# Latent attention in another order: keys ahead of the contexts, values ahead of the scores, the output product last

## The edit

TensorE's order from the query product on becomes: latent transposed, keys, contexts, contexts transposed, values of image 1, values of image 0, scores, output product. The output product is written to columns of the key banks (p45) that the keys leave free. The keys rotate in buffers of their own (r3, r4). VectorE takes the latent's norm ahead of the queries' rotation, the keys' first multiplication behind the queries', the scaling of the contexts ahead of the sum of the rotated queries, and the softmax ahead of the residual sum and its norm; the normalising of T moves to the head of the next step. ScalarE copies both halves of the transposed contexts; VectorE copied one of them before. GpSimd's two last operations change places.

```diff
...
-            ckn=(PAIR, 64), ckT=(64, PADDED + 15), r1=(128, 6, PAIR), r2=(128, 6, PAIR), qT=(128, 6, 128), kT=(128, 6, PAIR),
+            ckn=(PAIR, 64), ckT=(64, PADDED + 15), r1=(128, 6, PAIR), r2=(128, 6, PAIR), r3=(128, 6, PAIR), r4=(128, 6, PAIR), qT=(128, 6, 128), kT=(128, 6, PAIR),
...
+        wo_ps = p["p45"][0:PAIR, 512 - WIDTH:512]
...
                     pe.wait_ge(s["PT0"], A - 1)
                     pe.wait_ge(s["PT1"], A - 1)
                     pe.transpose(ck_ps, b["ckn"][:], keep["ident"][0:PAIR, 0:PAIR]).then_inc(s["ck_ps"], 1)
+                    pe.wait_ge(s["ckT"], A)
+                    pe.wait_ge(s["rk1"], A - 1)
+                    pe.wait_ge(s["sk"], A - 1)
+                    pe.wait_ge(s["hb"], A - 1)
+                    rotary(b["wk"], p["p45"], of_keys).then_inc(s["k_ps"], 1)
                 if B is not None:
                     pe.wait_ge(s["imm"], 1)
                     pe.wait_ge(s["PT0"], B)
...
                                 mm = pe.matmul(ps[64 * im:64 * im + 64, i * HD0:(i + 1) * HD0],
                                                b["PT"][rows, im, i, :], b["V"][rows, im, i, :], start=True, stop=True)
                     mm.then_inc(s["ctx_ps"], 1)
-                if A is not None:
-                    pe.wait_ge(s["ckT"], A)
-                    pe.wait_ge(s["rk1"], A - 1)
-                    pe.wait_ge(s["sk"], A - 1)
-                    rotary(b["wk"], p["p45"], of_keys).then_inc(s["k_ps"], 1)
-                if B is not None:
                     pe.wait_ge(s["C0"], B)
                     pe.wait_ge(s["C1"], B)
                     for j in range(6):
...
                     pe.wait_ge(s["imm"], 1)
                     pe.wait_ge(s["C1"], A - 1)
                     values(1, p["p1"], s["v1_ps"])
-                if B is not None:
-                    pe.wait_ge(s["CT0"], B)
-                    pe.wait_ge(s["CT1"], B)
-                    for j in range(6):
-                        mm = pe.matmul(p["p0"][0:PAIR, 0:WIDTH], b["CT"][:, j, :], b["wo"][:, j, :], start=j == 0, stop=j == 5)
-                    mm.then_inc(s["wo_ps"], 1)
-                if A is not None:
-
+                    pe.wait_ge(s["imm"], 1)
+                    pe.wait_ge(s["C0"], A - 1)
+                    values(0, p["p0"], s["v0_ps"])
                     pe.wait_ge(s["imm"], 1)
                     pe.wait_ge(s["qT"], A)
                     pe.wait_ge(s["kT"], A)
-                    pe.wait_ge(s["CT1"], A - 1)
-                    pe.wait_ge(s["CT0"], A - 1)
+                    pe.wait_ge(s["CT"], A - 1)
                     for im in range(2):
                         for a in range(2):
                             for i in range(NI):
...
                                                b["qT"][rows, i, PATCHES * im:PATCHES * im + SLOT], b["kT"][rows, i, PATCHES * im:PATCHES * (im + 1)],
                                                start=True, stop=True)
                     mm.then_inc(s["s_ps"], 1)
-                    pe.wait_ge(s["imm"], 1)
-                    pe.wait_ge(s["y"], A - 1)
-                    values(0, p["p0"], s["v0_ps"])
+                if B is not None:
+                    pe.wait_ge(s["CT"], B)
+                    for j in range(6):
+                        mm = pe.matmul(wo_ps, b["CT"][:, j, :], b["wo"][:, j, :], start=j == 0, stop=j == 5)
+                    mm.then_inc(s["wo_ps"], 1)
             steps(pe, step)
...
                     dve.wait_ge(s["conv"], A)
                     dve.wait_ge(s["hb"], A - 1)
                     dve.tensor_tensor(b["hs"][:], p["p1"][0:PAIR, 0:WIDTH], b["posb"][:], ALU.add).then_inc(s["h"], 1)
+                if T is not None:
+                    dve.wait_ge(s["rstd2"], T)
+                    dve.wait_ge(s["X"], T - 1)
+                    dve.wait_ge(s["stored"], (T - 1) * 16)
+                    dve.wait_ge(s["again"], (T - 1) * 16)
+                    dve.tensor_scalar(b["xn"][:], b["y"][:], b["mv2"][:, 0:1], b["rstd2"][:], ALU.subtract, ALU.mult).then_inc(s["xn"], 1)
                 if B is not None:
                     dve.wait_ge(s["pt1_ps"], B)
                     dve.tensor_copy(b["PT"][:, 1, :, :], p["p67"][:, 512:512 + NI * SLOT].rearrange("p (i r) -> p i r", i=NI)).then_inc(s["PT1"], 1)
...
                     dve.wait_ge(s["rstd"], A)
                     dve.tensor_scalar(b["ckn"][:], ckv_ps, b["mv"][:, 0:1], b["rstd"][:], ALU.subtract, ALU.mult).then_inc(s["ckn"], 1)
+                    dve.wait_ge(s["ck_ps"], A)
+                    dve.tensor_scalar(b["ckT"][:, 0:PAIR], ck_ps, b["lng"][:], b["lnb"][:], ALU.mult, ALU.add).then_inc(s["ckT"], 1)
                     dve.wait_ge(s["q_ps"], A)
                     dve.tensor_tensor(six(b["r1"][:]), turned(p["p23"][:]), cos, ALU.mult).then_inc(s["rq1"], 1)
-                    dve.wait_ge(s["ck_ps"], A)
-                    dve.tensor_scalar(b["ckT"][:, 0:PAIR], ck_ps, b["lng"][:], b["lnb"][:], ALU.mult, ALU.add).then_inc(s["ckT"], 1)
+                    dve.wait_ge(s["k_ps"], A)
+                    dve.tensor_tensor(six(b["r3"][:]), turned(p["p45"][:]), cos, ALU.mult).then_inc(s["rk1"], 1)
                     dve.wait_ge(s["sq"], A)
                     dve.tensor_tensor(six(b["r2"][:]), six(b["qs"][:]), sin, ALU.mult).then_inc(s["rq2"], 1)
-                    dve.wait_ge(s["rq1"], A)
-                    dve.wait_ge(s["rq2"], A)
-                    dve.tensor_tensor(b["qT"][:, :, 0:PAIR], b["r1"][:], b["r2"][:], ALU.add).then_inc(s["qT"], 1)
                 if B is not None:
                     dve.wait_ge(s["ctx_ps"], B)
                     dve.wait_ge(s["rz"], B)
...
                         dve.tensor_tensor(b["C"][:, :, a, :], ps[:, 0:NI * HD0].rearrange("p (i d) -> p i d", i=NI),
                                           b["rz"][:, a, :].unsqueeze(2).to_broadcast([128, NI, HD0]), ALU.mult).then_inc(sem, 1)
                 if A is not None:
-                    dve.wait_ge(s["k_ps"], A)
-                    dve.wait_ge(s["qT"], A)
-                    dve.tensor_tensor(six(b["r1"][:]), turned(p["p45"][:]), cos, ALU.mult).then_inc(s["rk1"], 1)
-                if B is not None:
-                    dve.wait_ge(s["ct_ps"], B)
-                    dve.tensor_copy(packed(b["CT"][:, 3:6, :]), slots(p["p67"][:, 512:512 + 384], 3)).then_inc(s["CT1"], 1)
-                if A is not None:
+                    dve.wait_ge(s["rq1"], A)
+                    dve.wait_ge(s["rq2"], A)
+                    dve.tensor_tensor(b["qT"][:, :, 0:PAIR], b["r1"][:], b["r2"][:], ALU.add).then_inc(s["qT"], 1)
                     dve.wait_ge(s["sk"], A)
-                    dve.tensor_tensor(six(b["r2"][:]), six(b["ks"][:]), sin, ALU.mult).then_inc(s["rk2"], 1)
+                    dve.tensor_tensor(six(b["r4"][:]), six(b["ks"][:]), sin, ALU.mult).then_inc(s["rk2"], 1)
                     dve.wait_ge(s["rk1"], A)
                     dve.wait_ge(s["rk2"], A)
-                    dve.tensor_tensor(b["kT"][:], b["r1"][:], b["r2"][:], ALU.add).then_inc(s["kT"], 1)
+                    dve.tensor_tensor(b["kT"][:], b["r3"][:], b["r4"][:], ALU.add).then_inc(s["kT"], 1)
+                    dve.wait_ge(s["s_ps"], A)
+                    dve.tensor_tensor(b["E"][:], heads_of(p["p67"][:]), mask, ALU.add).then_inc(s["masked"], 1)
+                    dve.wait_ge(s["masked"], A)
+                    dve.tensor_reduce(b["mx"][:], b["E"][:], AX.X, ALU.max).then_inc(s["mx"], 1)
+                    dve.wait_ge(s["mx"], A)
+                    dve.tensor_tensor(b["E"][:], b["E"][:], b["mx"][:].unsqueeze(3).to_broadcast([128, 2, NI, PATCHES]), ALU.subtract).then_inc(s["shifted"], 1)
                 if B is not None:
                     dve.wait_ge(s["wo_ps"], B)
                     dve.wait_ge(s["hb"], B)
-                    dve.tensor_tensor(b["y"][:], p["p0"][0:PAIR, 0:WIDTH], b["hb"][:], ALU.add).then_inc(s["y"], 1)
+                    dve.tensor_tensor(b["y"][:], wo_ps, b["hb"][:], ALU.add).then_inc(s["y"], 1)
                     dve.wait_ge(s["y"], B)
                     dve.bn_stats(b["st2"][:], b["y"][:]).then_inc(s["st2"], 1)
                     dve.wait_ge(s["imm"], 1)
...
                     dve.bn_aggr(b["mv2"][:], b["st2"][:]).then_inc(s["mv2"], 1)
                     dve.wait_ge(s["mv2"], B)
                     dve.tensor_scalar(b["ve2"][:], b["mv2"][:, 1:2], 1e-5, None, ALU.add).then_inc(s["ve2"], 1)
-                if A is not None:
-
-                    dve.wait_ge(s["s_ps"], A)
-                    dve.tensor_tensor(b["E"][:], heads_of(p["p67"][:]), mask, ALU.add).then_inc(s["masked"], 1)
-                    dve.wait_ge(s["masked"], A)
-                    dve.tensor_reduce(b["mx"][:], b["E"][:], AX.X, ALU.max).then_inc(s["mx"], 1)
-                    dve.wait_ge(s["mx"], A)
-                    dve.tensor_tensor(b["E"][:], b["E"][:], b["mx"][:].unsqueeze(3).to_broadcast([128, 2, NI, PATCHES]), ALU.subtract).then_inc(s["shifted"], 1)
```

(18 more changed lines are left out.)

## What the kernel has to compute

```python
q = (x @ Wq).reshape(b, t, H, D).transpose(0, 2, 1, 3)
ckv = x @ Wdown                                  # 64 wide
ckv = (ckv - mu) * rsqrt(var + 1e-05) * ln_g + ln_b
kv = (ckv @ Wup).reshape(b, t, 2, H, D)
k, v = kv[:, :, 0], kv[:, :, 1]                  # heads to the front
q, k = _apply_rope(q, cos, sin), _apply_rope(k, cos, sin)
wei = softmax(where(causal, q @ k.T * D ** -0.5, -inf))
out = (wei @ v).reshape(b, t, H * D) @ Wo + bo
h = _layernorm(h + out)
```

## Where the time went without the edit

| | |
|---|---|
| time, median of 3 executions | 5423.31 us (5417.52 to 5424.22) |
| the profiled execution: time, span | 5428.21 us, 5426.4 us |
| TensorE matmuls busy | 4358.4 us (80%) |
| VectorE busy | 2447.3 us (45%) |
| ScalarE busy | 1784.6 us (33%) |
| GpSimd busy | 1985.0 us (37%) |
| embedding product (L198), first and last start | 20.9 us, 769.1 us |

### One profiled run, no edit

One profiled execution on the slowest core, in us unless ns is written; L12 is line 12 of the kernel. 1 busy time (PEld: TensorE's weight loads), 2 busy tenths in 40 slices (PEclk: granted clock), 3 DMA queues, 4 the chain that ended last, 5 costly groups with the idle time before them and its releaser, 6 DMA issues. The chain is left out here.

```text
span 5426.4 us, 95520 instructions
## 1 busy us (share of the span) xinstructions
PE 4358.4 (80%) x32090; PEld 3582.8 (66%) x32090; DVE 2447.3 (45%) x5962; ACT 1784.6 (33%) x4803; POOL 1985.0 (37%) x2093
## 2 busy tenths in 40 slices
PE   7888877979999996007888888898888888895881
PEld 5767767977888885005666666676666666675881
DVE  4555545752222222335663366625663366524113
ACT  2333333431122221004443344424443344421330
POOL 0000004552222223764554355534553355531115
PEclk8888888999999998556778877796778877795995
DMA  1000000006666664220000000000000000002552
GB/s 36 16 16 18 18 11 19 0 19 201 204 209 213 211 204 138 51 45 1 0 0 8 10 0 0 0 7 10 0 0 7 10 0 0 0 0 89 171 171 73
DMA packets 113904, 296.66 MB, mean 55 GB/s; under 512 B 31946, under 2 KB 55530, under 8 KB 113714
## 3 DMA queue, kind: packets, MB, share of 16 engines
q1 hardware_dynamic: 83458, 243.82, 13.7%
q0 software_dynamic: 30384, 52.05, 4.5%
HBM read 262.29 MB, written 33.48 MB: 55 GB/s over the span
## 5 line engine op out<-in xcount | busy, mean ns | idle before, releaser
L806 DVE TENSOR_TENSOR ex_inter<-ex_gu,ex_sg 116x192 f32<-116x192 f32 x512 | 150.5, 352 | 682.6 <-ACT ex_sg L767 682.6
L683 POOL DMA_INDIRECT ex_xe<-x_rows,ex_ids x192 | 191.7, 999 | 686.3 <-PE ex_pT L695 622.8
L710 PE MATMUL ex_gu<-ex_xT,ex_wgu 128*116 128x192 f32 x2048 | 367.1, 333 | 15.6 <-DVE ex_xT L800 13.1
L710 PEld LDWEIGHTS ex_gu<-ex_xT,ex_wgu 128*116 128x116 f32 x2048 | 328.3, 180 | 52.1 <-issue 51.2
L1405 POOL TENSOR_TENSOR ba_cd<-ba_cT,ba_own 96x588 f32<-96x588 f32 x256 | 337.8, 1338 | 10.0
L1069 PE MATMUL ba_p<-ba_kd,ba_qT 96*64 96x294 f32 x1024 | 224.9, 571 | 133.4 <-issue 105.0
L1394 POOL TENSOR_TENSOR ba_E<-ba_E,ba_eye 128x588 f32<-128x588 f32 x128 | 178.6, 1396 | 410.3 <-ACT ba_E L1346 410.3
L767 ACT ACTIVATE ex_sg<-ex_gu 116x192 f32<-116x192 f32 x512 | 127.8, 336 | 514.9 <-PE ex_gu L715 514.9
L1238 DVE TENSOR_TENSOR ba_kd<-ba_kT,ba_own 96x588 f32<-96x588 f32 (+1 forms) x256 | 241.6, 982 | 109.5 <-ACT ba_kT L1318 109.5
L1124 PEld LDWEIGHTS ba_p<-ba_V,ba_PT 128*64 128x64 f32 x3072 | 243.8, 184 | 47.3 <-issue 35.7
L1157 PE MATMUL ba_p<-keep_XT,lw_wi 97*128 (+3 forms) x768 | 271.5, 510 | 2.1 <-issue 2.1
(11 more groups left out here) (303 smaller groups left out, 10393.7 us busy)
## 6 DMA issues: line engine op xcount, KB each, us to landing
ex_wgu<-wgu SPq DMA_DIRECT2D x128, 696.0 KB, 5.7
ex_wdn<-wdn SPq DMA_DIRECT2D x64, 768.0 KB, 4.7
mx_cur<-wa SPq DMA_DIRECT2D x57, 675.0 KB, 4.2
slot_out<-ex_ys SPq DMA_DIRECT2D x64, 288.0 KB, 4.8
la_xp<-xp SPq DMA_DIRECT2D x32, 294.0 KB, 2.9
moe_out<-mx_ob SPq DMA_DIRECT2D x57, 96.0 KB, 4.1
mx_w<-w SPq DMA_DIRECT2D x1, 4608.0 KB, 14.1
slot_token<-rt_token,rt_into POOLq DMA_INDIRECT x192, 2.1
```

The lines of the kernel that those rows point to most:

```text
L683: pool.indirect_dma_start(b["xe"][:, i % 2, c, :], None, d["x_flat"], bass.IndirectOffsetOnAxis(ap=ids[:, 3 * i + c:3 * i + c + 1], axis=0 ...
L710: pe.matmul(bank[half][f], w[:, at:at + FC], x[:, 0, :], start=half == 0, stop=False)
L806: dve.tensor_tensor(b["inter"][:, at, f, :], p["gu"][0:FC, 512 * f + CAP:512 * f + 2 * CAP], b["sg"][:, f, :], ALU.mult).then_inc(inter[f], 1)
```

## Timing with the edit

Run time went up by 0.67%.

The kernel after takes 5460.81 us (median of 4 executions, 5451.15 to 5462.58) against 5423.77 us before: the ratio is 1.0067 with a 95% interval of 1.0049 to 1.0084, so it is slower by 37 us. The profiled execution took 5451.15 us, with a span of 5449.4 us.

A forecast was written before the change was run, and what follows sets the result against it. TensorE was taken to bound the opening block's 32 turns of 23.90 us; 1.1 us of waits and 3 us of clock saved make 4.1 us a turn, 131 us in all, 5292 us. Predicted 5300 us, range 5268 to 5392.

The forecast's parts named there:

- the forecast's sum for a kept clock: Opening block, 32 turns: 1.1 us of waits and 3 us of clock saved, 4.1 us a turn, 131 us in all, 5292 us.
- The wait for the scaled contexts: TensorE's longest wait in an opening-block turn, 2.09 us before; about 1.2 us was to be left.
- the one ahead of the keys: New TensorE wait of the keys' product for ckT in each opening-block turn, forecast at some 0.5 us.
- the one for the transposed contexts: TensorE's wait of 0.71 us a turn, forecast to go because both value products now cover the copy.
- the output product would fill the time of the softmax: In each opening-block turn, the output product, now behind the scores, covers the softmax; no saving was counted for it.
- if 1.2 us of idling no longer lets the clock fall: Opening-block turn: the shortened wait keeps TensorE's clock full, saving 3 us more a turn; taken as likelier than not.
- if it still falls, only 35 us go: Fall-back for the opening block: the clock still falls, only the shorter waits count, 35 us saved, 5388 us.
- The way to a slower kernel: Clock falls at the new wait too, keys and contexts at half: about 4 us more a turn, 5516 us; slower 0.04.
- 3 us a turn hang on the kept clock: Opening-block turn: about 6.7 us at half clock, some 6 us of them busy, so about 3 us lost.

## Looking back

### Why the prediction was wrong

The forecast was 5300 us (5268 to 5392) and faster; the kernel takes 5460.81 us, 1.0067 times the 5423.77 us before.

The main cause: with the new order TensorE's granted clock is at half for more of each turn than before, although TensorE waits less. Over 600 us of the opening block the mean clock is 0.74 after and 0.85 before. As rows show only the levels 0.50 and 1.00 (others where a stretch holds a change of level), an estimate from these means is 52% of 25.0 us at half, 13.0 us a turn, against 30% of 23.9, 7.2 us. With the same order and six large products that nobody reads, placed in the two waits that are left, the mean clock is 1.00 (over 500 us), a turn 19.70 us and the time 5293.15 us; the forecast's sum for a kept clock was 5292 us. The new order with a kept clock was worth what was forecast; the lost clock took all of that and 37 us more.

- **The waits came out as forecast, and one more went.** The wait for the scaled contexts was to be 1.2 us and is 1.21, the one ahead of the keys 0.5 and is 0.46, and the one for the transposed contexts was to go and went. The forecast said that the output product would fill the time of the softmax, but its sum put that at nothing: before, TensorE waited 0.70 us a turn for the probabilities, and this wait went too, because the output product and the embedding product now stand behind the scores. Waits fell by 1.9 us a turn, not by 1.1.
- **The step that failed is "if 1.2 us of idling no longer lets the clock fall, which I take as likelier than not".** It took the length of the one wait as what decides, and no row stood behind it. In the kernel after, the clock falls in the middle of the contexts' products, ahead of that wait, in two turns of three, and some 1.6 us behind it in the third. Either place alone is enough. With large products in the wait ahead of the keys alone, the wait of 1.21 us stayed open and the clock fell behind it in turn after turn (23.9 us each from the third on, 5422.52 us in all). With large products in the wait of 1.21 us alone, it fell in the keys or the contexts in most turns (5358.71 us). With both waits filled by small products of the contexts' kind, TensorE was busy 597 of 600 us by the trace and the mean clock was 0.74 all the same (5448.59 us): filling the waits is not enough. With large products in the same two places it stayed at 1.00 over 500 us. The keys' and contexts' products, on 64 and 49 of 128 rows, stood next to each other before as well, but contexts first and with no wait ahead of them, and the clock fell only behind both, in a wait of 2.09 us.
- **The fall-back, "if it still falls, only 35 us go", failed with it.** It took the time at half for the same as before, about 7 us a turn. Before, the clock fell just ahead of the transposes and was back within the output product, two steps on, ahead of the scores. After, it falls as early as the contexts, and values and scores stand ahead of the output product: the scores take up to 4.14 us in place of 2.25, and the value products and the output product run mostly at half too. Busy time grew by 3.0 us a turn and waits shrank by 1.9, so a turn takes 1.1 us more: 36 us over 32 turns, and in the profiled execution some 30 us from the first embedding product to the last, where 37 us were measured for the kernel.
- **The way to a slower kernel was named rightly in part**, the clock falling early enough for contexts to run at half, but given 4%, and sized at 93 us where 37 were measured. The keys keep full speed in the turns looked at, and the contexts lose some of theirs in two turns of three; that values, scores and the output product would run at half was left out.
- **That 3 us a turn hang on the kept clock came true in the new order and not in the old one.** With both waits of the new order filled, TensorE's busy time without the fill is 17.1 us a turn against 20.31 before. With the long wait of the kernel before filled by large products, the time was 5417.87 us, no more than 6 us less. In two thirds of its turns the next wait, for the copy of the transposed contexts behind the swap of the keys on ScalarE, grew from 0.71 to 2.06 us, and the clock fell behind it instead; in the other third it fell already in the keys.
- **The output product last was no loss.** With it put back ahead of the scores, the clock was back at the start of the scores, but waits of 1.2 us for the probabilities and 0.5 us for the embedded tokens opened, behind which the clock fell again in every second turn: 5578.95 us.

The Trainium skill, in "TensorE: Matmul & The Clock Gate", section "A second HAM failure mode: psum-queue depth-cycling", tells of a bf16 kernel in which TensorE idles briefly between groups of products often enough for the clock to go back and forth between its two levels. This case agrees as to the going back and forth: in each turn of the kernel after the granted clock goes from 1.00 to 0.50 or back. But with the waits filled by small products it went on with TensorE busy 597 of 600 us by the trace, so idling that the trace shows is not the whole cause here.

What stays open: which property of the keys' and contexts' products lets the clock fall. No run varied their rows or columns alone, and the two fills differ in both. The ends of products are modelled in the trace, so very short pauses between small products are not ruled out as the cause. The changes to the order of VectorE, ScalarE and GpSimd were not undone by themselves.

### What to carry to other kernels

When a reordering on TensorE shortens waits, look at the granted clock of each stretch before counting the saved time: products that are kept from full speed can cost more than the waits did. Where small products and short waits come together, try filling the waits with a few large products that nobody reads; if the kernel gets faster and the granted clock rises, as here from 0.74 to 1.00, the clock was the price. Whether real large products, moved there, do the same without extra work was not tried here. A fill is worth its price only if no other wait behind it takes over, so follow the chain to the next wait first.

### What the runs showed of the hardware that was not expected

- Extra work made a kernel faster: six large products a turn (12 entries in the trace), 2.25 us at full clock, cut the turn from 25.03 to 19.70 us.
- The clock fell with TensorE busy by the trace: with the waits filled by small products, in a turn of 26.92 us with 26.89 us of busy time, it was full ahead of the contexts' products (and 0.61 over a stretch of 3.60 us that holds most of them) and at half behind them.
- The same code, nearly without waits, has good and bad turns side by side: with the small products, 19.70 us at a clock of 1.00 and 26.92 us at 0.68, and ten executions between 5410.37 and 5464.91 us.
